# A two-layer graph network on one core: where three sorts run, how typed rows are stored, and where a bias is added

**Profiler page.** The page is one execution under the profiler, slowest core; times in us unless marked ns, Lnnn a source line. Parts: engine busy times, 40 slices in busy tenths (PEclk is TensorE's granted clock), DMA queues, the critical chain, the costliest instruction groups (busy, mean ns, idle before and its releaser), DMA issues.

```text
span 2651.1 us, 45259 instructions
## 1 busy us (share of the span) xinstructions
PE 2068.6 (78%) x12610; PEld 1587.3 (60%) x12610; DVE 1740.7 (66%) x5397; ACT 1519.1 (57%) x5301; POOL 1449.5 (55%) x1476
## 2 busy tenths in 40 slices
PE   3116546778999788888888888889988877899995
PEld 1015435567777577776666566657666655677773
DVE  4775844436777577776555778875698883555553
ACT  0002124767788555567777998765657773555553
POOL 4067854316777576767555777743000006777776
PEclk9998577989999899998787999999999997999998
DMA  0016595877666555558665555552233332333331
GB/s 18 21 31 151 134 128 156 238 206 238 198 204 217 143 181 160 174 165 270 225 205 192 182 157 162 168 161 75 67 120 116 116 101 77 92 95 100 97 96 44
DMA packets 264196, 376.32 MB, mean 142 GB/s; under 512 B 58107, under 2 KB 117169, under 8 KB 263946
## 3 DMA queue, kind: packets, MB, share of 16 engines
q1 hardware_dynamic: 204666, 286.88, 34.2%
q0 software_dynamic: 44928, 86.48, 13.4%
q10 hardware_dynamic: 14352, 0.06, 0.8%
HBM read 204.64 MB, written 173.38 MB: 143 GB/s over the span
## 4 chain that ended last, share of the span: by engine, by line
PE 30%; POOL 26%; ACT 14%; issue 13%; DVE 8%; DMA 5%; SPq 2%; POOLq 0%; ACTq 0%; DVEq 0%
POOL store L755 19%; PE bank L1002 7%; POOL out L758 7%; ACT junk L1211 7%; PE bank L1005 6%; PE bank L980 4%; PE bank L956 4%; PE bank L952 4%; ACT store L1229 3%; DMA x_table<-store 2%; DVE rows_all L1361 2%; ACT store L1146 2%; DMA store<-in_x,xd_i 2%; PE bank L1098 1%; ACT store L1153 1%
## 5 line engine op out<-in xcount | busy, mean ns | idle before, releaser
L1146 ACT ACTIVATE store<-bank 128x512 f32<-128x512 f32 (+1 forms) x699 | 405.4, 587 | 655.3 <-PE bank L952 505.7
L952 PE MATMUL bank<-ident,store 128*128 128x128 f32 x2368 | 409.2, 306 | 165.1 <-DMA store<-in_x,rows_all 74.2
L952 PEld LDWEIGHTS bank<-ident,store 128*128 128x128 f32 x2368 | 302.9, 156 | 345.1 <-issue 189.5
L758 POOL DMA_INDIRECT out<-rows_all,put_i x196 | 206.6, 1054 | 395.7 <-DMA out<-store 336.3
L1211 ACT ACTIVATE junk<-bank 128x128 bf16<-128x128 f32 x980 | 257.1, 277 | 265.7 <-PE bank L956 265.7
L755 POOL DMA_INDIRECT store<-in_x,rows_all x212 | 246.6, 1163 | 262.1 <-DVE rows_all L1473 111.0
L980 PE MATMUL bank<-w_root,store 128*128 128x128 f32 x1568 | 244.4, 304 | 132.8 <-ACT store L1146 99.7
L1580 DVE SCALAR_TENSOR_TENSOR store<-bank,store 128x512 f32<-128x512 f32 x196 | 134.8, 688 | 313.7 <-PE bank L956 252.9
L980 PEld LDWEIGHTS bank<-w_root,store 128*128 128x128 f32 x1568 | 212.3, 209 | 173.4 <-ACT store L1146 133.5
L1002 PE MATMUL bank<-u2c,store 128*128 128x128 f32 x1568 | 233.9, 296 | 86.1 <-ACT store L1229 86.1
L1002 PEld LDWEIGHTS bank<-u2c,store 128*128 128x128 f32 x1568 | 204.8, 204 | 118.5 <-ACT store L1229 118.5
(11 more groups left out here) (274 smaller groups left out, 4156.6 us busy)
## 6 DMA issues: line engine op xcount, KB each, us to landing
store<-in_x SPq DMA_DIRECT2D x195, 256.0 KB, 4.1
x_table<-store SPq DMA_DIRECT2D x195, 256.0 KB, 3.7
out<-store SPq DMA_DIRECT2D x195, 256.0 KB, 3.2
store<-linear SPq DMA_DIRECT2D x98, 256.0 KB, 3.4
x_twice<-store SPq DMA_DIRECT2D x68, 256.0 KB, 3.4
store<-x_twice SPq DMA_DIRECT2D x68, 256.0 KB, 3.0
store<-x_table SPq DMA_DIRECT2D x59, 256.0 KB, 2.9
store<-in_L_gnn_W_rel SPq DMA_DIRECT2D x212, 64.0 KB
```

Source lines behind the costliest of these rows:

```text
L758: pool.indirect_dma_start(table, bass.IndirectOffsetOnAxis(at, 0), src, None, bounds_check=N - 1, oob_is_err=False).then_inc(s, 16)
L952: ins = tr(turn_ps[use % 2][:, j * P:(j + 1) * P], tiles[:, j, :], ident[:, :])
L1146: return act.activation(dst, src, ACT.Copy)
```

**Starting point.**

| what | value |
|---|---|
| time, median of 3 | 2666.92 us (2663.76 to 2669.44) |
| profiled execution | 2652.88 us, span 2651.1 us |
| busy share of the span | PE 78%, DVE 66%, ACT 57%, POOL 55% |
| first typed gather on POOL | 157.9 us |
| first dense matmul (L980) | 336.8 us |
| first and last gather from `y_table` | 603.6 us, 857.0 us |
| POOL waits for stores of `y_table` before the first of them | 55.1 us |
| last L0 matmul | 1453.7 us |
| POOL waits for the last dense store before it puts output rows | 336.3 us, until about 2190 us |
| share of POOL's two indirect lines (L755, L758) in the chain that ended last | 26% |

**Computes.**

```python
# layer 0
seg = dst * 16 + edge_type                       # mean of x[src] within each (dst, type)
agg = segment_sum(x[src], seg) / max(count, 1)
y = relu(einsum('nri,rio->no', agg, W_rel) + x @ W_root + bias)
x1 = layernorm(x + y)
# layer 1
h = relu(concat(x1[src], x1[dst], edge_attr) @ msg_W1 + msg_b1)
aggregated = segment_sum(h @ msg_W2 + msg_b2, dst)
u = relu(concat(x1, aggregated) @ upd_W1 + upd_b1)
updated = layer_norm(x1 + (u @ upd_W2 + upd_b2)) * ln_gamma + ln_beta
out = layernorm(x1 + updated)
```

**Patch.** Four things are changed.

1. The sort of edge numbers by slot moves from the S steps into the sort at the front, so that two sorts (`BY_SLOT_SRC`, `BY_SLOT_ID`) end ahead of the first typed gather; the S steps hold only the sort by destination. 
2. Source and edge number are both known when a typed group is stored, so both go in with one copy, and the late column store of edge numbers by ScalarE's queue is gone. The rows of a group are stored four to a partition in one contiguous run of 4 x 130 words, and the index of a row is permuted to match (`row_i`, seven more small VectorE operations in run step 0).
3. `upd_b2` is added to the transposed `x1` while ScalarE takes it from PSUM (`take_turned_x1`). Since `(x1 + b) @ centre` holds the bias, the three-row matmul leaves each L1 and C step; `u1_b` and `msg_b1` are lowered by what `b` adds to the other two products, once at the start.
4. An L0 step's matmuls come one step later behind its transposes (`m = n - 2`), all that follows moves by one, `zxT` has three buffers, and node loads are issued two steps ahead instead of three.

The estimates in `LOAD` are changed and with them `PLAN`; the A steps are planned 10 us earlier.

```diff
-    L0_STEPS, L1_STEPS, C_STEPS = NG + 5, NG + 8, 2 * (NB + 5)
+    L0_STEPS, L1_STEPS, C_STEPS = NG + 6, NG + 8, 2 * (NB + 5)
...
-    LOAD = {"T": (0.1, 1.7, 2.2), "S": (6.4, 0.2, 0.8), "R": (9.0, 0.2, 1.0), "L0": (1.8, 2.4, 1.8), "L1": (3.9, 5.2, 3.5),
-            "P": (1.1, 0.0, 0.7), "J": (0.2, 1.0, 1.0), "B": (2.9, 1.0, 2.7), "A": (0.0, 0.0, 0.0), "C": (2.7, 3.4, 4.9)}
+    LOAD = {"T": (0.1, 1.7, 2.2), "S": (3.9, 0.1, 0.5), "R": (9.0, 0.2, 1.0), "L0": (1.9, 2.4, 2.0), "L1": (4.1, 5.5, 3.7),
+            "P": (1.2, 0.0, 1.0), "J": (0.2, 1.0, 1.0), "B": (3.2, 1.0, 3.0), "A": (0.0, 0.0, 0.0), "C": (2.8, 3.6, 4.8)}
...
-    edge_steps += [(a_ready + TURN * (n + 1) + 4.0, "A", n) for n in range(NB)]
+    edge_steps += [(a_ready + TURN * (n + 1) - 6.0, "A", n) for n in range(NB)]
...
-        L0X, L0T, L0S = 5, 2, 6
+        L0X, L0T, L0S = 5, 3, 6
...
     # SyncE
-                wide = D + 1 if n < LATE else D + 2
-                dst = y_table[n * GROUP:(n + 1) * GROUP, 0:wide].rearrange("(t p) d -> p t d", p=P)
-                sp.dma_start(dst, ty[n % 2][:, :, 0:wide]).then_inc(t_kept[n % 2], 16)
+                dst = y_table[n * GROUP:(n + 1) * GROUP].rearrange("(p t) d -> p (t d)", t=4)
+                sp.dma_start(dst, ty_flat[n % 2]).then_inc(t_kept[n % 2], 16)
...
-                    load_x(n + 3)
-                    store_x1(n - 5)
-                    if n == L0_STEPS - 1:
-                        store_x1(n - 4)
+                    load_x(n + 2)
+                    store_x1(n - 6)
...
     # GpSimd
-            pool.wait_ge(t_late, 16)
...
     # TensorE
             for k in range(7, 15):
                 turn_y(BY_SLOT_SRC, k - 1)
+                turn_y(BY_SLOT_ID, k - 1)
                 turn_x(BY_SLOT_SRC, k)
+                turn_x(BY_SLOT_ID, k)
             turn_y(BY_SLOT_SRC, 14)
+            turn_y(BY_SLOT_ID, 14)
...
             def l0_step(n):
-                m = n - 1
+                m = n - 2
...
                     for t in range(4):
-                        mm(ps[:, t * D:(t + 1) * D], uxT[m % L1T][:, t * P:(t + 1) * P], centre[:, :],
-                           start=False, stop=False, skip_group_check=True)
-                    bias_rows(2, ps[:, :], u_v_ps)
+                        ins = mm(ps[:, t * D:(t + 1) * D], uxT[m % L1T][:, t * P:(t + 1) * P], centre[:, :],
+                                 start=False, stop=True, skip_group_check=True)
+                    ins.then_inc(u_v_ps, 1)
...
     # ScalarE
+            def take_turned_x1(use, dst):
+
+                act.wait_ge(turned_ps, use + 1)
+                act.activation(dst, turn_ps[use % 2][:, :], ACT.Identity, bias=ub2_col[:, 0:1]).then_inc(turned, 1)
+
...
                     copy(ty[m % 2][:, :, 0:D], four(tY_ps[:, :]))
-                    ins = copy(ty[m % 2][:, :, D], src_by_type[:, 4 * m:4 * m + 4])
-                    if m >= LATE:
-                        ins = copy(ty[m % 2][:, :, D + 1], id_f[:, 4 * m:4 * m + 4])
-                    ins.then_inc(t_y, 1)
+                    copy(ty[m % 2][:, :, D:D + 2], edge_f[:, 4 * m:4 * m + 4, :]).then_inc(t_y, 1)
...
-                if stream == "R" and n == 0:
-                    act.wait_ge(by_type_id, 1)
-                    late_ids = y_table[0:LATE * GROUP, D + 1:D + 2].rearrange("(t p) d -> p (t d)", p=P)
-                    act.dma_start(late_ids, id_f[:, 0:4 * LATE], allow_slow_non_contiguous=True).then_inc(t_late, 16)
...
     # VectorE
-                both = (BY_DST, BY_SLOT_ID)
                 if n < 7:
-                    sort_early(both, n)
+                    sort_early((BY_DST,), n)
                 elif (n - 7) % 2 == 0:
-                    sort_x_pass(both, 7 + (n - 7) // 2)
+                    sort_x_pass((BY_DST,), 7 + (n - 7) // 2)
                 else:
-                    sort_y_pass(both, 7 + (n - 7) // 2)
+                    sort_y_pass((BY_DST,), 7 + (n - 7) // 2)
...
+            by_slot = (BY_SLOT_SRC, BY_SLOT_ID)
             for k in range(7):
-                sort_early((BY_SLOT_SRC,), k)
+                sort_early(by_slot, k)
             for k in range(7, 15):
-                sort_x_pass((BY_SLOT_SRC,), k)
-                sort_y_pass((BY_SLOT_SRC,), k)
+                sort_x_pass(by_slot, k)
+                sort_y_pass(by_slot, k)
```

More of the change, by code:

```diff
@@ L107, in build @@
             emit("S")
-            if done["S"] == SORT_STEPS:
-                T_AT_SORTED = done["T"]
             continue
@@ L118, in build @@
             todo = [f for f in fused if f not in order1]
-            if todo and done["L0"] >= todo[0] + 7:
+            if todo and done["L0"] >= todo[0] + 8:
                 g = todo[0]
@@ L157, in build @@
         ("T", NT + 1), ("S", SORT_STEPS), ("R", 4), ("P", NB + 1), ("J", 4), ("B", NB + 5), ("A", NB), ("C", C_STEPS)))
-    LATE = min(NT, T_AT_SORTED + 2)
     place1 = {g: m for m, g in enumerate(order1)}
@@ L212, in words @@
             return store[:, k:k + n, :].rearrange("p a b -> p (a b)")
-        places = [[rows_all[:, :, :].rearrange("p t d -> p (t d)"), 0], [words(13, 17), 0]]
+        places = [[rows_all[:, :, :].rearrange("p t d -> p (t d)"), 0], [words(14, 17), 0]]
         def scratch(size, where=0):
@@ L227, in flat_slots @@
             return [store[:, k + i, :] for i in range(n)]
-        L0X, L0T, L0S = 5, 2, 6
-        zx, zxT, zs = slots(0, L0X), flat_slots(5, L0T), slots(7, L0S)
+        L0X, L0T, L0S = 5, 3, 6
+        zx, zxT, zs = slots(0, L0X), flat_slots(5, L0T), slots(8, L0S)
         L1X, L1T, L1R = 6, 3, 6
-        ux, uxT, uuT, uq, ur = slots(13, L1X), flat_slots(19, L1T), store[:, 22, :], four(store[:, 23, :]), slots(24, L1R)
+        ux, uxT, uuT, uq, ur = slots(14, L1X), flat_slots(20, L1T), store[:, 23, :], four(store[:, 24, :]), slots(25, L1R)
         TX, TW = 4, 3
[L237 to L240, removed]
+        tx, txT = slots(31, TX), flat_slots(35, 2)
+        ty_flat = [words(37, 3)[:, i * 4 * YROW:(i + 1) * 4 * YROW] for i in range(2)]
+        ty = [a.rearrange("p (t d) -> p t d", t=4) for a in ty_flat]
+        tw = slots(40, TW)
+        tile_type = store[0:1, 43, 0:TYPED].bitcast(I32)
         PY = 4
-        py = [words(30, 5)[:, i * 4 * YROW:(i + 1) * 4 * YROW].rearrange("p (t d) -> p t d", t=4) for i in range(PY)]
-        ends_d = words(30, 5)[:, PY * 4 * YROW:PY * 4 * YROW + 2 * TILES]
+        py = [words(31, 5)[:, i * 4 * YROW:(i + 1) * 4 * YROW].rearrange("p (t d) -> p t d", t=4) for i in range(PY)]
+        ends_d = words(31, 5)[:, PY * 4 * YROW:PY * 4 * YROW + 2 * TILES]
         HALF_TILES = TILES // 2
-        m_words = words(43, 2)
+        m_words = words(44, 2)
         m_in = [m_words[:, c * TILES:(c + 1) * TILES] for c in range(2)]
         m_out = [m_words[:, (2 + c) * TILES:(3 + c) * TILES] for c in range(2)]
-        at_end = store[:, 45, 0:2 * TILES].rearrange("p (t a) -> p t a", a=2)
-        ends_t, carry_t = store[:, 32, :], four(store[:, 33, :])
+        at_end = store[:, 40, 0:2 * TILES].rearrange("p (t a) -> p t a", a=2)
+        ends_t, carry_t = store[:, 33, :], four(store[:, 34, :])
         BX, BE = 4, 4
-        bx, bxT, bs = slots(35, BX), flat_slots(30, 2), slots(32, 3)
+        bx, bxT, bs = slots(36, BX), flat_slots(31, 2), slots(33, 3)
         beq = slots(42, BE)
@@ L258, in build @@
         cxT, caT, ch, cuT, cq = store[:, 8, :], store[:, 9, :], four(store[:, 10, :]), store[:, 11, :], four(store[:, 12, :])
-        cfT, ceq, ccr = flat_slots(30, 3), slots(33, 2), slots(35, CK)
+        cfT, ceq, ccr = flat_slots(31, 3), slots(34, 2), slots(36, CK)
         cgT, cr = flat_slots(42, 2), slots(44, 2)
@@ L271, in build @@
         u1_b = sb("u1_b", [P, 1])
+        ub2_col = sb("ub2_col", [P, 1])
         gamma = sb("gamma", [P, D])
         beta = sb("beta", [P, D])
-        bias = sb("bias", [3, 3, D], BF16)
+        bias = sb("bias", [3, 2, D], BF16)
         ones3 = sb("ones3", [3, P], BF16)
@@ L338, in build @@
         enc_w = scratch(256).bitcast(I32)
-        src_by_type, id_by_type, id_f = scratch(256).bitcast(I32), scratch(256).bitcast(I32), scratch(256)
-        WHOLE = ((1, 1), (7, 7), (8, 8), (15, 15), (16, 16), (17, 17), ("low8", 255), ("low15", 32767), ("low17", 131071), ("low31", -1))
+        src_by_type, id_by_type = scratch(256).bitcast(I32), scratch(256).bitcast(I32)
+        edge_f = words(37, 3)[:, 8 * YROW:8 * YROW + 2 * TYPED].rearrange("p (t a) -> p t a", a=2)
+        WHOLE = ((1, 1), (2, 2), (3, 3), (7, 7), (8, 8), (15, 15), (16, 16), (17, 17), ("low7", 127), ("low8", 255), ("from9", -512), ("low15", 32767), ("low17", 131071), ("low31", -1))
         consts_i = scratch(len(WHOLE)).bitcast(I32)
@@ L346, in build @@
         dec_pay, slot_f = scratch(256).bitcast(I32), scratch(256)
+        row_i = [scratch(256).bitcast(I32) for _ in range(5)]
         base_slot, gap_slot, gap_in, no_slot = scratch(R), scratch(R), scratch(R), scratch(PER)
@@ L364, in build @@
```

(85 more changed lines are left out.)

15 lines of the change are left out of this document (removed).

**After the run.** New time over old: 0.9888, so faster.

The changed kernel takes 2640.45 us (median of 5, 2630.21 to 2645.16) against 2666.92 us. The ratio is 0.9888, with a 95% interval of 0.9855 to 0.9921. That is a gain of about 1%, clear of the noise but within the 2% that the prediction calls the same (chance 0.03): 26 us by the two medians, 30 us by the ratio, where 85 us were predicted, and outside the range that was given (2545 to 2635). The profiled execution went from 2652.88 to 2634.48 us, its span from 2651.1 to 2632.8 us.

A forecast was written before the change was run, and what follows sets the result against it. Dense steps were taken to bound the kernel until about 2190 us, then GpSimd's gathers and puts. Terms of 43 + 17 + 4 + 17 + 12 = 93 us, about 85 kept, gave 2582 us, between 2545 and 2635.

The forecast's parts named there:

- until about 2190 us the dense steps alone set the end: Whole kernel up to 2190 us: dense steps set the end, so an earlier edge stage helps only by starting dense work earlier.
- an L1 step goes from 4.50 to 4.17 us: L1 alone: without the 0.33 us bias matmul a 4.17 us step still fits VectorE; 130 such steps give 43 us.
- 64 us for the bias matmul in all: Bias matmul removed: 43 us from L1 alone, 17 us from 66 steps mixed with L0, 4 us from 12 C groups.
- two sorts together cost 30 us more than one: Front of the kernel: two sorts together in an idle stretch should cost perhaps 30 us more than one.
- L0 starts 15 to 20 us earlier: Start of L0: some 15 to 20 us earlier through the moved sort, entered in the sum as 17 us.
- longer stored runs and the deeper L0 step give 10 to 15 us: 345 to 603 us: longer y store runs and L0 not waiting for ScalarE's copy give 10 to 15 us, summed as 12.
- behind 2190 us GpSimd sets the pace: After 2190 us: GpSimd's gathers and puts set the pace, so the 37 later C groups give nothing.
- The lower granted clock: Whole kernel: VectorE and the clock may take some gain back, so about 85 of 93 us were kept.

**Why the prediction was wrong: too few L1 steps were ready ahead of the first C group.**

The main cause: TensorE ran out of L1 steps (the dense steps of layer 1) that it could do, and stood still for 81 us in one piece. The first edge group of layer 1 (C) can start only once GpSimd has put the last finished `x1` row; call this point the seam. Ahead of the seam only those L1 steps can run whose `x1` is handed on directly or stored a second time. The new order of work has 115 of them there, where the kernel before has 134. TensorE was through with them 155 us earlier (1614 instead of 1769 us). Of that some 85 us are the 19 missing steps at 4.5 us, which had to be done behind the seam, and about 70 us are dense work that was really earlier; this is an estimate from the two counts. The puts came only 48 us earlier (first gather 1689 instead of 1737 us). At 4.19 us a step the 19 steps are 80 us, about as long as the wait.

This was tested by one change of the order: with 27 more groups stored a second time, so that 14 more L1 steps stood ahead of the seam, the wait fell from 81 to 27 us and the time from 2640 to 2581 us (the kernel before took 2667 us beside the one and 2659 us beside the other; the ratios are 0.9888 and 0.9715). That this is nearly the predicted 2582 us is a coincidence, since it is another kernel than the one predicted.

Step by step:

- The prediction held that until about 2190 us the dense steps alone set the end, so that a shorter L1 step or an earlier L0 comes off the end. This is the step that failed: the wait at the seam and the new order of work were put at nothing, and measured 81 us and 19 steps. In the kernel before, the rows for C were being gathered from 1737 us, and TensorE came to the seam at about 1770 us and waited 4.5 us there, for `attr_kept`. So dense work ahead of the seam could gain some 30 us before it met the puts. The puts couldn't come earlier by one stream alone either: the last `x1` store (1471 us) and the edge stream's last gather ahead of its puts (1478 us) met within 7 us. The change moved that gather by 56 us and the store by 97 us, so the gather set the start of the puts.
- It held that an L1 step goes from 4.50 to 4.17 us without the 0.33 us matmul. Right ahead of C: 4.19 us. Behind C it came out as 4.22 us on average (from 1818.65 us, 82 steps to the start of the last at 2165.0 us) against 4.51 us (from 1896.1 us, 63 steps to 2180.0 us). VectorE is busy 317 of 336 us there, and in 11 of the 82 steps it sets the pace, at 4.3 to 4.4 us a step, as the lines below show; in the others, at about 4.2 us, the chain goes mostly through ScalarE and TensorE.

  The chain of waits of the changed kernel, in such a stretch of L1 behind C (start us, us, what):

```profile
1900.05 1.01 DVE store L1618 x4
...
1902.05 0.87 DVE store L1605 x3
...
1902.94 0.70 DVE store L1610
...
1904.43 1.02 DVE store L1618 x4
```

- It added up 64 us for the bias matmul in all. Mis-sized. With this part alone on the kernel before, the time went from 2659 to 2616 us, 43 us (ratio 0.9853, interval 0.9812 to 0.9895). 39 us of the sum lay ahead of C (22 us with L1 alone, 17 us in steps mixed with L0); but L0 ended only 6 us earlier (1447.4 against 1453.7 us) and the first C matmul came 14 us earlier (1762 against 1777 us), as the last of GpSimd's puts started only at 1745 us. The rest was gained behind C.
- It held that two sorts together cost 30 us more than one, and that with this L0 starts 15 to 20 us earlier. The first was 39 us (sources known at 189 instead of 150 us). L0 did start 57 us earlier (280 instead of 337 us), but by the order of work and not by the sorts: the lower estimate for a sort step put 16 instead of 27 typed steps ahead of L0, and with that estimate alone put back L0 started at 334 us, only 3 us earlier than in the kernel before. The waits of the sorts did shrink: two interleaved sorts at the front lost 6 us to waits for TensorE's turns, while two in the middle had lost 56 us to them.
- It held that longer stored runs and the deeper L0 step give 10 to 15 us. Stores of `y_table` land in 2.5 us instead of 3.5 us at the median. The L0 step's wait for ScalarE's copy fell from 99.7 us to under 20 us, but other waits took its place: TensorE now waits 63.9 us for node loads, a wait that the kernel before doesn't have, and 59 instead of 33 us for VectorE. Node loads are issued one step less ahead; no run puts that back alone, so that it is the cause is not shown.

  TensorE's waits (us in total, times, longest us), before and then after:

```profile
PE bank L980 <- ACT store L1146: 99.7, 73, 13.7
```

```profile
PE bank L951 <- DMA store<-in_x: 63.9, 26, 9.6
PE bank L979 <- DVE store L1580: 59.0, 78, 10.2
```

  That L0 ended 97 us earlier is mostly its start, 57 us, and the 10 fewer L1 steps mixed into it, some 40 us. With orders that are nearly alike the gain is smaller: from its first to its last root matmul L0 took 1085 us in the changed kernel with the old sort estimate (69 L1 steps mixed in) and 1107 us in the kernel before with the bias part alone (67 mixed in). At the end none of it shows: with the bias matmul put back and all other parts and the new order kept, the kernel took 2657 against 2659 us, ratio 0.9997 (0.998 to 1.0013), and TensorE waited 58 us for the first C gather.
- It held that behind 2190 us GpSimd sets the pace, so that shorter C steps give nothing there. The length of this stretch stayed nearly the same: 467 us from the last L1 step to the end, against 470 us.
- It didn't look at the estimates behind the order of work. Their sort step was lowered from 6.4 to 3.9 us, which let 80 instead of 59 dense L0 steps in ahead of the first gather from `y_table`. Putting only that number back started these gathers 38 us earlier, but the last `x1` store came 61 us later, since L0 began later and had 69 instead of 57 L1 steps mixed in. GpSimd stood 57 us ahead of its puts, TensorE still waited 67 us at the seam, and the kernel took the same time (ratio 0.9893 against 0.9888). This order only exchanged one wait for another.

The Trainium skill, page "DMA: Bandwidth & Descriptors", section "Why small descriptors are slow (HBM only)", says that each descriptor carries a fixed overhead on top of its bytes. The trace agrees in its direction: with four rows of 520 bytes stored as one run, where each row of 516 or 520 bytes had been a run of its own, the landing of a group's store went from 3.5 to 2.5 us at the median. The Trainium skill, page "ScalarE: Activation LUTs", section "What ACT_TABLE_LOAD costs", says that a bias read from a [128,1] operand adds about 93 ns to an activation. The trace agrees: taking a turned `x1` tile from PSUM took 674 ns instead of 580 ns in the L1 stretch behind C (windows 1900 to 2190 us before, 1830 to 2166 us after).

```profile
L1146 ACT ACTIVATE store<-bank 128x512 f32<-128x512 f32 x63 | 36.4, 580 | 0.0
```

```profile
L1162 ACT ACTIVATE store<-bank,ub_col 128x512 f32<-128x512 f32 x78 | 52.5, 674 | 0.0
```

**What to carry to other kernels.**

When streams with fixed order meet at a seam, find for each of them when it arrives there, and how much work the other may do ahead of it. An idle time of nearly zero says only that the other stream is there first; by how much it is first (some 30 us here) is the most that a gain ahead of the seam can bring, unless the other stream moves too. An earlier arrival can also mean that work was moved behind the seam, so count the steps on both sides. If a cost estimate steers a static order, read what the new order does (how many steps are ready ahead of the seam) as a part of the change of its own. A cheap test of such a cause is to add ready work ahead of the seam and to leave everything else as it is.

**What was not expected of the hardware.**

Two sorts interleaved on VectorE cost less than two apart: exchanges of one sort alone followed each other at 0.53 us in the kernel before (91.49, 92.02, 92.55 us), while two interleaved took 0.81 us a pair in the changed kernel, where 1.06 us would be two apart. An exchange is two instructions, a minimum and a maximum, and an exchange waits by the program for the exchange of its own sort before it. The instructions are nearly as long in both (281 to 297 ns). One that needs the result of the last instruction starts 0.33 us after it, and an independent one 0.20 us after it. First one sort alone before, then two interleaved after:

```profile
91.49 0.29 DVE L1361 TENSOR_TENSOR rows_all<-rows_all 128x128 f32<-128x128 f32 x1
91.69 0.29 DVE L1362 TENSOR_TENSOR rows_all<-rows_all 128x128 f32<-128x128 f32 x1
92.02 0.29 DVE L1361 TENSOR_TENSOR rows_all<-rows_all 128x128 f32<-128x128 f32 x1
```

```profile
129.91 0.28 DVE L1359 TENSOR_TENSOR rows_all<-rows_all 128x128 f32<-128x128 f32 x1
130.11 0.28 DVE L1358 TENSOR_TENSOR rows_all<-rows_all 128x128 f32<-128x128 f32 x1
130.31 0.28 DVE L1359 TENSOR_TENSOR rows_all<-rows_all 128x128 f32<-128x128 f32 x1
```

GpSimd's 196 puts of `x1` rows took longer wherever the bias matmul was gone: 255 us from the first to the last in the kernel before and also in the changed kernel with the matmul put back, but 264 us in the changed kernel and 273 us in the kernel before with the bias part alone. The mean of one put was 0.99 us in the first two, 1.03 and 1.07 us in the others. So a faster dense stream slowed the stream for which it then waited; why is open.

The lower granted clock of the changed kernel (0.883 against 0.920 over the span of the profiled executions) doesn't explain the missing gain. The time doesn't follow this number: the kernel before took 2647.55 us in a run at 0.887 and 2667.42 us in one at 0.920, the changed kernel 2630.21 us at 0.911 and 2645.16 us at 0.913. In the 81 us in which TensorE had almost nothing to do the mean granted clock was 0.57, between its two levels of 1.2 and 2.4 GHz, while it was 1.00 in the L1 stretch behind C and, from 345 to 603 us, 0.87 against 0.81 in the kernel before.
